# A two-layer image and graph network on one core: whole convolutions between the transposes, in place of convolutions cut in half

**Profiler page.** The page is one execution under the profiler, slowest core; times in us unless marked ns, Lnnn a source line. Parts: engine busy times, 40 slices in busy tenths (PEclk is TensorE's granted clock), DMA queues, the critical chain, the costliest instruction groups (busy, mean ns, idle before and its releaser), DMA issues.

```text
span 1450.4 us, 36599 instructions
## 1 busy us (share of the span) xinstructions
PE 832.4 (57%) x13362; PEld 651.1 (45%) x13362; DVE 1079.8 (74%) x2730; ACT 452.4 (31%) x810; POOL 878.2 (61%) x891
## 2 busy tenths in 40 slices
PE   0333433339999936655999836666666465635431
PEld 0322332227777726652343325555556464534421
DVE  6999889878887847978666575666666566787887
ACT  0233233225555538842333302211212121212110
POOL 0055566547777750004777777777777777777770
PEclk9999997559988957866999955555555555555555
DMA  7200000022222240003111111111111111111110
GB/s 165 34 22 23 26 30 30 29 57 62 61 58 59 62 164 16 31 14 31 10 10 10 10 10 12 12 12 12 12 14 12 12 12 12 12 25 12 26 24 15
DMA packets 82063, 45.72 MB, mean 32 GB/s; under 512 B 59719, under 2 KB 75887, under 8 KB 81650
## 3 DMA queue, kind: packets, MB, share of 16 engines
q0 software_dynamic: 27632, 19.12, 8.2%
q1 hardware_dynamic: 52210, 22.36, 7.2%
q10 hardware_dynamic: 2064, 2.10, 0.7%
HBM read 28.10 MB, written 15.93 MB: 30 GB/s over the span
## 4 chain that ended last, share of the span: by engine, by line
POOL 39%; issue 13%; DVE 3%; DMA 1%; PE 0%; POOLq 0%; DVEq 0%; ACT 0%
POOL edges_rows L338 38%; DMA table<-edges_rows 1%; DVE all_stack L2253 0%; POOLq L76 0%; DVE all_stack L2255 0%; DVE edges_work L1950 0%; DMA edges_rows<-table,edges_src 0%; PE edges_acc L2522 0%; PE edges_acc L2511 0%; PE edges_acc L2503 0%; DVE all_x_sb L2256 0%; DVE all_x_sb L2257 0%; DVE edges_rows L1942 0%; DVE edges_work L1946 0%; DVE edges_as_sb L1953 0%
## 5 line engine op out<-in xcount | busy, mean ns | idle before, releaser
L338 POOL DMA_INDIRECT edges_rows<-table,edges_src x576 | 565.9, 982 | 175.6 <-issue 175.6
L194 DVE TENSOR_TENSOR sorting_keys<-sorting_keys 128x512 f32<-128x512 f32 (+2 forms) x370 | 210.4, 610 | 7.5 <-ACT sorting_keys L319 3.6
L744 POOL DMA_INDIRECT x_rows<-mixture_sent,mixture_slot x128 | 142.5, 1113 | 108.3 <-DVE mixture_slot L804 69.8
L749 POOL DMA_INDIRECT y_rows<-mixture_yt,mixture_xin x144 | 156.7, 1088 | 59.6 <-issue 35.1
L2572 ACT ACTIVATE edges_hotT<-edges_h 128x1024 bf16<-128x1024 bf16 x72 | 69.8, 1021 | 319.5 <-PE edges_h L2465 319.5
L1088 PE MATMUL mixture_bank<-mixture_xT,sorting_w_part 128*128 128x128 bf16 x864 | 109.7, 231 | 9.8 <-DVE mixture_hidden L893 4.4
L1088 PEld LDWEIGHTS mixture_bank<-mixture_xT,sorting_w_part 128*128 x864 | 82.5, 101 | 35.3 <-issue 18.3
L2522 PE MATMUL edges_acc<-edges_term_parts,edges_work 128*128 128x20 bf16 x1728 | 51.7, 179 | 69.6 <-DVE edges_term_parts L1874 69.6
L2522 PEld LDWEIGHTS edges_acc<-edges_term_parts,edges_work 128*128 128x128 bf16 x1728 | 49.2, 104 | 77.1 <-issue 77.1
L2503 PE MATMUL edges_acc<-edges_end_parts,edges_work 128*128 128x4 bf16 x1728 | 51.1, 166 | 51.0 <-DVE edges_end_parts L1874 51.0
L2503 PEld LDWEIGHTS edges_acc<-edges_end_parts,edges_work 128*128 128x128 bf16 x1728 | 49.1, 104 | 56.7 <-issue 56.7
(11 more groups left out here) (475 smaller groups left out, 2045.9 us busy)
## 6 DMA issues: line engine op xcount, KB each, us to landing
edges_rows<-table,edges_src POOLq DMA_INDIRECT x576, 2.4
mixture_xin<-x_rows SPq DMA_DIRECT2D x144, 49.0 KB, 1.8
all_eo<-y_rows SPq DMA_DIRECT2D x6, 512.0 KB, 6.2
y_rows<-mixture_yt,mixture_xin POOLq DMA_INDIRECT x144, 2.4
sorting_w<-in_L_ffn_w_dram SPq DMA_DIRECT2D x4, 512.0 KB, 8.5
x_rows<-mixture_sent,mixture_slot POOLq DMA_INDIRECT x128, 2.3
out_dram<-all_x_sb SPq DMA_DIRECT2D x8, 256.0 KB
constants_src_i<-in_L_ffn_edge_index_dram SPq DMA_DIRECT2D x1, 1024.0 KB, 5.0
```

The costliest lines, as they stand in the source:

```text
L194: self.st.mark(dve.tensor_tensor(target[half], source[0], source[1], (ALU.min, ALU.max)[half]))
L338: pool.indirect_dma_start(to, None, rows, where).then_inc(done, 16)
L744: pool.indirect_dma_start(x_rows, bass.IndirectOffsetOnAxis(ap=slot[g % 2][:, c, t:t + 1], axis=0), now[c][:, t, :], None).then_inc(scatte ...
L749: pool.indirect_dma_start(y_rows, bass.IndirectOffsetOnAxis(ap=xin[j % XB][:, ROWX - 2:ROWX - 1].bitcast(U32), axis=0), yt[j % YB][:, :], ...
```

**Timings so far.**

| | before |
|---|---|
| time, median of 3 | 1450.98 us (1449.96 to 1452.23) |
| the profiled execution: its own time | 1452.23 us |
| the profiled execution: span | 1450.4 us |
| DVE busy | 1079.8 us (74%) |
| POOL busy | 878.2 us (61%) |
| PE busy | 832.4 us (57%) |
| ACT busy | 452.4 us (31%) |
| stage `convolve`: first and last `turn` or `turn4` start | 540.74 and 639.17 us |
| its 1152 convolution matmuls (L1590) | 44.4 us busy, 12.6 us idle before them |

**Computes.**

```python
x = x + _L0_conv_ref(_ln_c(x), L0_conv_gamma)
t = _to_tokens(x)
t = t + _L0_ffn_ref(_ln_t(t), L0_ffn_gate_w, L0_ffn_gate_b, L0_ffn_w1, L0_ffn_w2, L0_ffn_w3)
x = _from_tokens(t, x)
x = x + _L1_conv_ref(_ln_c(x), L1_conv_kernel)     # Wb = where(w >= 0, 1, -1); 3x3, SAME, NHWC
t = _to_tokens(x)
t = t + _L1_ffn_ref(_ln_t(t), ..., L1_ffn_edge_index)   # attention over 262144 edges, then 4 experts
```

**Patch.** Each convolution of images 1 to 7 is issued as one run of 144 matmuls, where it was two runs of 72 with the transposes of the next image (or, at the last image, of the counts) between them. The convolution of image 1 moves ahead of the loop. In the loop the order is now: turn image b + 1, turn the result of image b - 1, convolve image b + 1. The transposes of the counts follow the convolution of image 7. The other engines' programs are as before.

```diff
-            def convolution(b, first, end):
+            def convolution(b):
                 pe.wait_ge(padded_ready, 6 * b + 6)
                 if b >= 2:
                     pe.wait_ge(y4_ready, b - 1)
-                for t in range(first, end):
+                for t in range(TB):
                     for n in range(2):
                         for tap in range(9):
...
-                if end == TB:
-                    ins.then_inc(conv_ready, 1)
+                ins.then_inc(conv_ready, 1)
 
             turn(0)
             turn(1)
-            convolution(0, 0, TB)
+            convolution(0)
             starts.turn_tops(pe, turns_ps, ident)
+            convolution(1)
             for b in range(1, B):
-                convolution(b, 0, TB // 2)
                 if b + 1 < B:
                     turn(b + 1)
-                else:
+                turn4(b - 1)
+                if b + 1 < B:
+                    convolution(b + 1)
+                if b == B - AHEAD:
                     starts.turn(pe, turns_ps, ident)
-                convolution(b, TB // 2, TB)
-                turn4(b - 1)
             turn4(B - 1)
```

**After the run.** Slower: a run takes 0.92% more time than it did.

| | before | after |
|---|---|---|
| time, median | 1450.66 us (1449.96 to 1452.83) | 1464.45 us (1463.46 to 1465.65) |
| ratio to before | | 1.0092 [1.0082, 1.0103] |
| the profiled execution: time, span | 1452.23, 1450.4 us | 1464.74, 1462.9 us |
| first `turn` to first matmul of the next stage (L2362) | 540.74 to 643.39: 102.65 us | 540.26 to 655.28: 115.02 us |
| idle of TensorE before L1590 | 12.6 us | 25.4 us |

The change made the kernel 13.8 us slower. In the profiled pair the span grew by 12.5 us, and the convolution stage by 12.37 us. What lies ahead of the stage was 0.5 us shorter and what lies behind it 0.6 us longer, so the loss is the stage's. The medians lie 1.3 us further apart than the spans, because the profiled execution of before was one of its longer ones.

What follows compares the result with a forecast made beforehand. It took a loop from TensorE to ScalarE and back to pace the stage. The last convolution 6.5 us late, plus about 4.5, less some 1 of slack, gave 10 us: 1451 + 10 = 1461 us, range 1454 to 1467.

Steps and rivals of the forecast that it cites:

- The loop grows from about 10.3 by 2.1 us, as a whole convolution takes 5.9 us: Loop from TensorE to ScalarE and back: the turn waits 5.9 us instead of 3.8, so 10.26 us grows by about 2.1.
- The first two images lose little: First two images of the convolution stage: the turn waits for VectorE anyway, so little changes.
- The fourth to sixth images lose 3.4 us, VectorE's lane search hides the rest: Fourth to sixth images: about 3.4 us lost in sum; VectorE's own pace and extra lane search hide the rest.
- The seventh convolution, whole, adds 3 us to the last turn: Seventh convolution, after a long idle stretch: whole, it delays the last turn some 3 us; last convolution about 6.5 late.
- The counts behind the last convolution add 3.5 us in the end, 4.5 for a half and a turn, less 1 of slack: End of the stage: VectorE waits for the counts, adding about 4.5 us for half and turn, less some 1 slack.
- Everything behind the stage waits for it: After the convolution stage: everything waits for its end, so the stage's 10 us delay goes whole into the kernel's time.
- The way to a time of 1450 us, by convolutions at the full clock and VectorE's earlier results: Not-slower case: unbroken convolutions take 4.5 us, loop near 11, VectorE's early results repay it; faster 0.04, within 0.2% 0.07.

**Why the prediction was right in its direction, and where its sizes missed.**

It foresaw 1461 us, slower by 10; the kernel took 1464.45 us, slower by 13.8. The order of events was foreseen; the durations at the lower clock were put too small.

**Main cause.** The turn of the next image, which starts ScalarE's padding, had been issued after half a convolution and now stands behind a whole one, and that whole convolution runs partly at the lower clock. TensorE stands still 4.2 to 4.5 us before five of the last six convolutions (3.4 us before the other), and these six took 5.67 to 7.08 us. With 64 matmuls of no use put into each of those idle stretches, the granted clock of a loop rose from 0.76 to 1.00, a convolution fell to 4.37 us, the loop from 13.35 to 10.66 us, and the kernel from 1464.45 to 1454.30 us, with the order of the change kept. The kernel before with 32 such matmuls in each of its idle stretches took 1450.24 us against 1450.89, within the noise: a half convolution fell from 3.63 to 2.27 us there, but the turn waited 1.53 us for VectorE instead. So of the 13.8 us about 9.7 need the slower clock (13.79 less the 4.06 us that remain between the two kernels with the filling; 8.4 by the length of the stage), and about 4 remain without it, each figure known to some 2 us. Of these 4 us some 0.8, at most 1.3, are the filling's own (an estimate from the trace): twice its matmuls ended only after the pads, and held the third convolution by 0.5 and the seventh by 0.8 us. Nor was the clock full throughout: around the seventh convolution (605 to 620 us) both kernels with the filling were granted 0.89. The clock is no second cause beside the order. It only costs what it does because the order put the whole convolution on the loop. The same order took the second half, 2.1 us, out of the time in which ScalarE pads, and so made the idle stretches longer, from 2.4 to 4.5 us.

The Trainium skill, in TensorE: Matmul & The Clock Gate, section "What's actually happening", says that a monitor sets the gate of the array's clock by how busy the engine has been recently. The trace agrees: the only thing added to the changed kernel was work in the idle stretches, and the granted clock of a loop went from 0.76 to 1.00, which is 2.4 GHz throughout the loop.

**"The loop grows from about 10.3 by 2.1 us, as a whole convolution takes 5.9 us": right mechanism, too small.** The 5.9 us were the sum of a slow half (3.63) and a fast half (2.26), taken from a trace in which TensorE had stood still 2.40 us. In the new order it stood still 4.49 us, and the loops from the third to the sixth convolution were 12.65, 13.11 and 13.35 us, against 11.40, 10.80 and 10.26 before: at the last of them the growth was 3.1 us, not 2.1. This is the term that was too small: durations were read at the clock of the old order, and the change itself altered that clock.

**"The first two images lose little": right.** The third convolution started at 568.18 us against 568.91, and the turn behind it at 574.39 against 573.53, 0.9 us late.

**"The fourth to sixth images lose 3.4 us, VectorE's lane search hides the rest": right in kind, too small.** The turns of the fifth, sixth and seventh image started 2.9, 5.9 and 7.6 us late, and the seventh convolution 5.9 us late (621.33 against 615.41). Between them VectorE runs its extra search for the bounds of the edges (the lane search), and ScalarE waits for it in both kernels, 3.67 us before and 1.99 us after. So 1.7 us were hidden and 5.9 stayed.

**"The seventh convolution, whole, adds 3 us to the last turn": right.** It took 7.04 us, and the last turn started 8.87 us late (628.21 against 619.34), 2.95 more. The last convolution started 8.4 us late, where 6.5 were foreseen.

**"The counts behind the last convolution add 3.5 us in the end, 4.5 for a half and a turn, less 1 of slack": right in size by luck, its parts were not.** From the start of the last convolution to the counts it was 5.56 us against 2.11, which is 3.45 more. Of this the second half is 2.26 us at the full clock, and the other 1.2 us are the lower clock. No turn came newly ahead of the counts: in both orders the last transposes ahead of that convolution are the same. There was no slack either: before, the transposes of the counts ended at 628.74 us and VectorE reached them at 628.78. With the counts alone put back between the halves of the last convolution the changed kernel took 1462.41 us, 2.0 less than the changed one; the half ahead of them still took 4.02 us. The kernel before with the counts alone moved behind the last convolution took 1453.62 us, 2.7 above its before.

**"Everything behind the stage waits for it": right.** The first matmul of the next stage started 11.89 us late, as late as VectorE read the counts, and the rest of the span gave none of it back.

**The way to a time of 1450 us, by convolutions at the full clock and VectorE's earlier results, did not come.** The filling of the idle stretches made that case real: the loop fell to 10.66 us, but the time to 1454.30 us only. No gain from VectorE's earlier results shows in it, and VectorE still stood still 2.80 us for the counts.

What stays open is the last 1 or 2 us. With the idle stretches filled and the counts back between the halves, the stage of the changed kernel was still 1.69 us longer than that of the kernel before with the filling, in one profiled execution of each. Up to 1.2 us of it can be the filling's own (0.5 us of hold at the third convolution, and at the seventh no more than the 0.67 us that VectorE still waited for the counts); the rest is put down to the late turns by elimination, and the times (1451.71 us, ratio 1.0005 [0.9996, 1.0014]) do not resolve it.

**What to carry to other kernels.**

Before work is merged into one run on TensorE, look for what is issued behind it and who is waiting for that: a short transposing group that feeds ScalarE belongs ahead of a long group that nobody waits for yet, even if the long one is ready. When an order makes TensorE's idle stretches longer, do not take its matmul durations from the old trace: read the same group at both granted clocks and carry both into the range. A cheap test of how much the clock takes is a filling of idle stretches with matmuls into a spare bank; where it changes nothing, as in the kernel before, another engine already sets the pace. Look whether the filling ends before the work behind it could start, as otherwise it adds a delay of its own.

**What the runs showed of the hardware.**

The same kind of idle stretch did not always give the same clock. In the kernel before, the half convolution that starts at 601.37 took 3.63 us after an idle stretch of 2.39 us; in the kernel that differs only in that the counts are turned last, which comes later in the stage, the same half took 2.27 us after the same stretch:

```profile
599.75 2.27 PE L1590 MATMUL convolve_conv<-all_sums,convolve_padded 128*128 128x64 bf16 x72 [2.39 <-ACT convolve_padded L1517]
```

In the changed kernel, after 4.49 us each time, the whole convolution took 6.83, 7.08 and 5.67 us. So one trace gives a sample of what the clock does and not its rule. Also unexpected was how much of a loss could be bought back by work without use: 64 matmuls an image, 3.74 us at the full clock, for 10.2 us of the kernel's time. The filling did not keep the clock up everywhere: in the loop where TensorE had first stood still 3.51 us for VectorE, the same 64 matmuls took 5.36 us.
